# A graph layer with seven relations: where sums are stored and spread, and when first loads, moments and the last turns stand

## The chip, the cores and the metric

The kernel runs on one core of one Trainium2 chip. The metric is the device time of one execution in microseconds (us), smaller is better. Times in the profile count from the start of its span; one profiled execution gives all rows.

## The reference

Sixteen batches of 512 nodes with 128 features, and for each batch a full 512 x 512 matrix of edge weights. Cut to what matters:

```python
h = jnp.maximum(_layernorm(x, axis=-1), 0.0)
eye = jnp.zeros_like(A1) + jnp.eye(N)
shifted = jnp.roll(eye, 1, axis=0)
A_fwd = [adj, adj, shifted]
A_list = A_fwd + [jnp.swapaxes(a, 1, 2) for a in A_fwd] + [eye]     # seven relations
HW = jnp.einsum('bnf,rfo->rbno', h, W[:, :F]) + jnp.einsum('rd,rdo->ro', W_edges, W[:, F:])[:, None, None, :]
AHW = jnp.einsum('rbnm,rbmo->rbno', A, HW)
out = x + jnp.max(AHW, axis=0) + b
```

The term from W_edges is a constant row for each relation. Multiplied by the adjacency it becomes that constant times the sum of a row (or column) of the matrix; those are the sums that this change is about.

## The kernel before

The sixteen batches are numbered b = 2k + q, with k from 0 to 7 and q 0 or 1; most buffers exist twice, one for each q. A matrix of 512 x 512 lies in four chunks of 128 rows (C = 4). Each fp32 operand of a product is split in two, a rounded one (`_hi`) and the rest (`_lo`), and a product is three matmuls (L889 to L891: hi x hi, lo x hi, hi x lo).

For a batch the kernel does this:

- SyncE (the SP queue) loads x (`load_x`, `reload_x`), the adjacency (`a_sb`, by `load_a` for the first two batches and `reload_a` later), the last column block again in 32 x 32 blocks (`a_blocks`), and x in blocks (`xp_sb`), and stores the output (`store`).
- TensorE turns the adjacency (`turn_a`, into `at_ps`) and h (`turn_h`). ScalarE rounds both (`round_a`, L448, and `round_at`, L461) and sums the rows on the way (`accum_out=sums`). GpSimd makes `a_lo` (`split_a`, L360), VectorE `at_lo` (`split_at`, L673). The fourth chunk of the turned matrix is turned by VectorE from `a_blocks` (into `at_last`) from batch 2 on.
- VectorE makes the moments of x (`moments`, L631, and `mean_and_variance`, L636), GpSimd the reciprocal deviation, ScalarE h (`normalise`, four activations, L471), VectorE `h_hi`, GpSimd `h_lo`.
- TensorE forms h times the matrix (`fwd`) and times the turned one (`bwd`), and then the products with the seven weights (`eye` for the three relations without a matrix, numbers 2, 5 and 6; `along` for 0, 1, 3 and 4). Before an `along`, ScalarE fills its bank with the constant times the sums (`fill`, L506). VectorE joins the seven by maximum into `best` (`join`).
- The sums lie as columns, and the fill needs them as rows on every partition. So they are turned (`turn_sums` on VectorE, L660; for batches 0 and 1 by TensorE, L886, with the copy `take_sums`), stored to DRAM (`store_sums`, four small DMAs, L211; `store_first_sums`, L501) and read back to all partitions (`spread_sums`, one DMA, L219).

Each engine takes its own list of instructions in the order written; semaphores make one wait for another. Nothing is reordered. DMAs issued by ScalarE stand in ScalarE's list, those of SyncE in SyncE's. The loop of `later_batches` runs batches 2 to 13 in pairs; batches 0, 1, 14 and 15 are written out, so that the start and the end have orders of their own. `step(k, q, left)` does batch b, the rest of the batch before (`prev`) and the first part of the batch after (`ahead`). In batch 15 (`left` = 0) the end follows: the last fills, `bwd_hi`, `bwd_lo`, joins, turns and two half outputs (`store_half`). The last batch takes its bias by nodes (`last_bias`, L332), which GpSimd adds to x.

`fill` waits for the spread of its batch (`sums_spread`) and, in the step, for the join that frees its bank. `split_fwd` gives `fwd_lo`, for which the next batch's first product waits; `split_ht` gives `ht_lo`, for which its first `eye` waits.

## Time and profile before

| | us |
|---|---|
| three runs | 211.07, 211.66, 211.66 (median 211.66) |
| the profiled execution | 211.07 |
| its span, first to last instruction | 209.2 |
| TensorE busy (granted clock 1.000 of full speed, 2.4 GHz) | 202.4 |
| VectorE busy | 193.4 |
| ScalarE busy | 183.3 |
| GpSimd busy | 168.7 |

PE is TensorE, DVE VectorE, ACT ScalarE, POOL GpSimd, SP SyncE; with a q at the end (SPq, ACTq) it is the engine's own list of DMA issues. A timeline row has the start, the time it took, engine, line, operation, out<-in and a count; in brackets stands how long the engine had been idle before it, and what ended that. Matmuls are pipelined: a row of 0.39 us is followed by the next 0.23 us after its start, and the ends are modelled. Successive rows of VectorE and ScalarE overlap by up to a tenth.

### The profile page before, as it was taken

To read this page: it belongs to the slowest core of one execution; us is meant where nothing else is said; L and a number is where in the kernel's file an instruction comes from. 1 tells how busy PE (TensorE), PEld (TensorE's weight loads), DVE (VectorE), ACT (ScalarE), POOL (GpSimd) and SP (SyncE) were. 2 spreads that over 40 slices of the span, in tenths; PEclk is the share of its full clock that TensorE was granted. 3 is DMA by queue.
4 is the path that set the end of the run, shared out by engine and by line. 5 is a ranking of instruction groups with operands and counts; after the bars stand their busy time and mean duration, and the time that the engine had idled before them with its cause. 6 is when DMAs were issued, how large, how long until landed. Compare 5 with 4: busy or idle time off the path is not lost.

```text
span 209.2 us, 5004 instructions
## 1 busy us (share of the span) xinstructions
PE 202.4 (97%) x1003; PEld 165.8 (79%) x1003; DVE 193.4 (92%) x416; ACT 183.3 (88%) x453; POOL 168.7 (81%) x181
## 2 busy tenths in 40 slices
PE   7799999999999999999999999999999999999992
PEld 5678788788888888888888888888888888888871
DVE  4789879999999999999999999999999999989874
ACT  4778999898999989899998989999898999989560
POOL 1276979989797988979798897979899797989820
PEclk9999999999999999999999999999999999999999
DMA  6996979889799999899998989798888988038513
GB/s 211 339 301 136 158 170 256 153 278 177 228 249 173 298 173 275 156 311 176 273 197 238 261 189 259 140 307 155 244 197 207 280 179 236 17 91 163 145 29 77
DMA packets 117776, 42.38 MB, mean 203 GB/s; under 512 B 97287, under 2 KB 107527, under 8 KB 117767
## 3 DMA queue, kind: packets, MB, share of 16 engines
q1 hardware_dynamic: 113936, 33.64, 69.6%
q10 hardware_dynamic: 3831, 8.64, 13.8%
q14 instruction: 6, 0.05, 0.1%
q8 instruction: 3, 0.05, 0.1%
HBM read 38.00 MB, written 4.26 MB: 202 GB/s over the span
## 4 chain that ended last, share of the span: by engine, by line
PE 93%; DMA 3%; DVE 1%; ACT 1%; issue 1%; DVEq 0%
PE rel_ps L889 12%; PE rel_ps L891 12%; PE rel_ps L890 12%; PE at_ps L866 10%; PE bwd_ps L889 7%; PE fwd_ps L891 7%; PE fwd_ps L889 7%; PE bwd_ps L891 7%; PE fwd_ps L890 7%; PE bwd_ps L890 7%; PE turn_ps L874 3%; DMA a_sb<-in_adj 3%; DVE best L702 1%; ACT L585 0%; PE rel_ps L1034 0%
## 5 line engine op out<-in xcount | busy, mean ns | idle before, releaser
L360 POOL TENSOR_TENSOR a_lo<-a_sb,a_hi 128x512 fp32r<-128x512 f32 x61 | 77.8, 1297 | 19.8 <-ACT a_hi L448 19.8
L506 ACT ACTIVATE rel_ps<-sum_all,c_col 128x512 f32<-128x512 f32 (+1 forms) x63 | 42.0, 686 | 5.8 <-DVE best L702 4.2
L702 DVE TENSOR_TENSOR best<-rel_ps,best 128x512 f32<-128x512 f32 x62 | 42.4, 684 | 2.8 <-PE rel_ps L891 2.0
L448 ACT ACTIVATE a_hi<-a_sb 128x512 fp32r<-128x512 f32 x64 | 39.6, 635 | 1.9 <-DMA a_sb<-in_adj 1.9
L673 DVE TENSOR_TENSOR at_lo<-at_ps,at_hi 128x512 fp32r<-128x512 f32 x48 | 32.8, 685 | 3.3 <-ACT at_hi L461 3.0
L461 ACT ACTIVATE at_hi<-at_ps 128x512 fp32r<-128x512 f32 x48 | 28.4, 592 | 6.6 <-PE at_ps L866 6.6
L889 PE MATMUL fwd_ps<-at_hi,h_hi 128*128 128x512 f32 x64 | 26.6, 416 | 0.0
L889 PE MATMUL bwd_ps<-a_hi,h_hi 128*128 128x512 f32 x64 | 26.6, 415 | 0.0
L866 PEld LDWEIGHTS at_ps<-ident,a_sb 128*128 128x128 f32 x184 | 21.9, 141 | 5.0 <-issue 1.0
L866 PE MATMUL at_ps<-ident,a_sb 128*128 128x128 f32 x184 | 25.3, 272 | 0.2
L891 PE MATMUL fwd_ps<-at_hi,h_lo 128*128 128x512 f32 x64 | 25.3, 395 | 0.0
L891 PE MATMUL bwd_ps<-a_hi,h_lo 128*128 128x512 f32 x64 | 25.2, 394 | 0.0
L890 PE MATMUL fwd_ps<-at_lo,h_hi 128*128 128x512 f32 x64 | 25.1, 391 | 0.0
L890 PE MATMUL bwd_ps<-a_lo,h_hi 128*128 128x512 f32 x64 | 25.0, 391 | 0.0
L471 ACT ACTIVATE h_sb<-x_sb,shift,rstd 128x128 f32<-128x128 f32 x60 | 24.7, 486 | 0.0
L699 DVE SCALAR_TENSOR_TENSOR best<-rel_ps,c_col,best 128x512 f32<-128x512 f32 x32 | 23.8, 744 | 0.2
L375 POOL TENSOR_TENSOR xb_sb<-xp_sb,bias_sb 128x512 f32<-128x512 f32 x15 | 21.8, 1453 | 0.8 <-DMA xp_sb<-in_x 0.8
L382 POOL TENSOR_TENSOR o_sb<-turned,xb_sb 128x512 f32<-128x512 f32 x15 | 19.8, 1322 | 3.0 <-DVE turned L709 3.0
L368 POOL TENSOR_TENSOR h_lo<-h_sb,h_hi 128x512 fp32r<-128x512 f32 x15 | 19.5, 1297 | 1.3 <-DVE h_hi L667 1.3
L889 PE MATMUL rel_ps<-ht_hi,w_hi 128*128 128x512 f32 x48 | 19.2, 401 | 0.0
L891 PE MATMUL rel_ps<-ht_hi,w_lo 128*128 128x512 f32 x48 | 19.0, 396 | 0.0
L667 DVE CAST h_hi<-h_sb 128x512 fp32r<-128x512 f32 x15 | 18.0, 1200 | 1.0 <-ACT h_sb L471 1.0
(107 smaller groups left out, 472.8 us busy)
## 6 DMA issues: line engine op xcount, KB each, us to landing
a_sb<-in_adj SPq DMA_DIRECT2D x28, 512.0 KB, 4.4
sum_all<-sums_dram ACTq DMA_DIRECT2D x15, 512.0 KB, 5.0
x_sb<-in_x SPq DMA_DIRECT2D x16, 256.0 KB, 5.2
xp_sb<-in_x SPq DMA_DIRECT2D x60, 64.0 KB, 3.0
out<-o_sb SPq DMA_DIRECT2D x60, 64.0 KB, 4.9
a_blocks<-in_adj SPq DMA_DIRECT2D x56, 64.0 KB, 2.3
a_sb<-in_adj SPq DMA_DIRECT2D x6, 256.0 KB, 5.9
sums_dram<-sum_rows ACTq DMA_DIRECT2D x52, 1.0 KB
```

Source lines behind the costliest of these rows:

```text
L360: pool.tensor_tensor(a_lo[q][:, j, :], a_sb[q][:, j, :], a_hi[q][:, j, :].bitcast(fp32), ALU.subtract).then_inc(a_lo_ready[j], 1)
L448: act.activation(a_hi[q][:, j, :], a_sb[q][:, j, :], ACT.Copy, accum_out=sums[q][:, j:j + 1]).then_inc(a_hi_ready[j], 1)
L461: act.activation(at_hi[q][:, i, :], at_from(b, i)[:], ACT.Copy, accum_out=sums[q][:, C + i:C + i + 1]).then_inc(at_hi_ready[i], 1)
L471: last = act.activation(h_sb[q][:, j, :], x_sb[q][:, j, :], ACT.Relu, bias=shift[q][:, j:j + 1], scale=rstd[q][:, j:j + 1])
L506: act.activation(to[:, cols], sum_all[q][:, 0 if r in FWD else 1, cols], ACT.Copy, scale=c_col[:, r:r + 1]).then_inc(after_it, 1)
L673: dve.tensor_tensor(at_lo[q][:, i, :], at_from(b, i)[:], at_hi[q][:, i, :].bitcast(fp32), ALU.subtract).then_inc(at_lo_ready[i], 1)
L699: dve.scalar_tensor_tensor(out=best[q][:], in0=held[:], scalar=c_col[:, r:r + 1], in1=best[q][:], op0=ALU.add, op1=ALU.max).then_inc(joine ...
L702: dve.tensor_tensor(best[q][:], held[:], best[q][:], ALU.max).then_inc(joined[r], 1)
L866: last = pe.transpose(at_from(b, i)[:, j * P:(j + 1) * P], a_sb[q][:, j, i * P:(i + 1) * P], ident[:])
L889: pe.matmul(out, w_hi_, m_hi, start=start, stop=False, skip_group_check=onto)
L890: pe.matmul(out, w_hi_, m_lo, start=False, stop=False, skip_group_check=onto)
L891: return pe.matmul(out, w_lo_, m_hi, start=False, stop=stop, skip_group_check=onto)
```

## The change

Eight edits of order; no instruction of the arithmetic is added or removed.

1. SyncE waits for the first slice of batch 0's adjacency (`a_loaded[0][0]`) before it goes on to batch 1's x and the weights.
2. SyncE's wait for the stored sums of batch 0 ahead of `load_a_blocks(1, 0)` is gone.
3. ScalarE, start: `round_a` of chunk 3 stands ahead of `round_at` of chunk 0; `spread_sums(0, 0)` stands one operation earlier.
4. ScalarE, batch 1: `store_first_sums(1)` stands inside the normalising of batch 2, after two of its four activations.
5. VectorE, batch 1: `moments` and `mean_and_variance` for batch 3 stand where the later batches have them.
6. The last batch's `store_sums` and `spread_sums` go from SyncE to ScalarE (both functions move into ScalarE's block), into its batch 15 step.
7. VectorE, batch 15: `turn_sums` stands behind `split_at` of chunk 3. ScalarE, end: the fill for relation 1 stands ahead of the one for relation 3 in `fwd_ps`.
8. SyncE, end: the output of batch 13 is stored before the bias by nodes is loaded.

```diff
@@ -204,22 +204,6 @@

             return nodes.rearrange("(c n) (g f) -> g n c f", n=Q, f=Q)

-        def store_sums(queue, k, q):
-
-            queue.wait_ge(sum_rows_ready, 2 * k + q + 1)
-            for g in range(G):
-                queue.dma_start(sums_dram[q][:, g * Q:(g + 1) * Q],
-                                sum_rows[q][g * Q:g * Q + S, :]).then_inc(sums_stored[q], 16)
-
-        def spread_sums(queue, k, q):
-
-            queue.wait_ge(sums_stored[q], 16 + G * 16 * k)
-
-            wait(queue, filled[BWD[1]], 2 * k + q - 1)
-            queue.dma_start(sum_all[q][:].rearrange("p t n -> p (t n)"),
-                            sums_dram[q].rearrange("s p -> (s p)").unsqueeze(0).to_broadcast([P, 2 * N])
-                            ).then_inc(sums_spread[q], 16)
-
         def store_half(queue, half):

             queue.wait_ge(half_out_ready[half], 1)
@@ -291,6 +275,8 @@
                 load_x(0, 0)
                 load_a(0, 0, 1)
                 load_a(0, 0, 3)
+
+                sp.wait_ge(a_loaded[0][0], 16)
                 load_x(0, 1)
                 load_w(EYE[:1], w_loaded)
                 load_w(EYE[1:], w_loaded)
@@ -300,8 +286,6 @@
                 load_w(BWD, w_rest_loaded)
                 reload_x(0, 0)
                 reload_a(0, 0)
-
-                sp.wait_ge(sums_stored[0], 16)
                 load_a_blocks(1, 0)
                 reload_x(0, 1)
                 load_by_blocks(bias_sb, bias, bias_loaded)
@@ -326,14 +310,11 @@
                 step(k, 0, True)
                 step(k, 1, True)
             step(PAIRS - 1, 0, False)
+            step(PAIRS - 1, 1, False)

             sp.wait_ge(a_lo_ready[0], B - 1)
             sp.wait_ge(a_turned[C - 2], B - 1)
             sp.dma_start(last_bias.rearrange("p (c o) -> p c o", o=O), by_nodes(bias)).then_inc(bias_by_nodes_loaded, 16)
-
-            store_sums(sp, PAIRS - 1, 1)
-            spread_sums(sp, PAIRS - 1, 1)
-            step(PAIRS - 1, 1, False)
             store(PAIRS - 1, 0)
             store_half(sp, 0)
             sp.wait_ge(out_stored[0], G * 16 * PAIRS)
@@ -468,6 +449,8 @@
                 wait(act, h_lo_ready, b - 1)
                 wait(act, h_turned, b - 1)
                 for j in range(C):
+                    if is_batch(b, 2) and j == C // 2:
+                        store_first_sums(1)
                     last = act.activation(h_sb[q][:, j, :], x_sb[q][:, j, :], ACT.Relu,
                                           bias=shift[q][:, j:j + 1], scale=rstd[q][:, j:j + 1])
                 last.then_inc(h_ready, 1)
@@ -499,6 +482,22 @@

                 act.wait_ge(sum_rows_ready, q + 1)
                 act.dma_start(sums_dram[q][:, :], first_sum_rows[q][:]).then_inc(sums_stored[q], 16)
+
+            def store_sums(k, q):
+
+                act.wait_ge(sum_rows_ready, 2 * k + q + 1)
+                for g in range(G):
+                    act.dma_start(sums_dram[q][:, g * Q:(g + 1) * Q],
+                                  sum_rows[q][g * Q:g * Q + S, :]).then_inc(sums_stored[q], 16)
+
+            def spread_sums(k, q):
+
+                act.wait_ge(sums_stored[q], 16 + G * 16 * k)
+
+                wait(act, filled[BWD[1]], 2 * k + q - 1)
+                act.dma_start(sum_all[q][:].rearrange("p t n -> p (t n)"),
+                              sums_dram[q].rearrange("s p -> (s p)").unsqueeze(0).to_broadcast([P, 2 * N])
+                              ).then_inc(sums_spread[q], 16)

             def fill(k, q, r, to, after_it, cols=slice(0, N)):

@@ -526,8 +525,8 @@
                 round_at(*ahead, 1)
                 act.wait_ge(c_ready, 1)
                 join_first(0, 0)
+                spread_sums(0, 0)
                 round_at(*ahead, 2)
-                spread_sums(act, 0, 0)
                 round_ht(*ahead)
                 round_at(*ahead, 3)
                 round_a(*ahead, 0)
@@ -555,10 +554,8 @@
                 if left:
                     ahead = after(k, q)
                     normalise(*ahead)
-                if second:
-                    store_first_sums(1)
-                elif left:
-                    store_sums(act, k, q)
+                if not second:
+                    store_sums(k, q)
                 act.wait_ge(joined[FWD[0]], b)
                 fill(*prev, BWD[0], rel_ps[BANK[BWD[0]]], filled[BWD[0]])
                 if second:
@@ -567,13 +564,14 @@
                 if left:
                     round_at(*ahead, 0)
                 else:
+                    spread_sums(k, q)
                     round_fwd(k, q)
                 if not second:
                     act.wait_ge(joined[FWD[1]], b)
                     fill(*prev, BWD[1], rel_ps[BANK[BWD[1]]], filled[BWD[1]])
                 if left:
                     round_at(*ahead, 1)
-                    spread_sums(act, k, q)
+                    spread_sums(k, q)
                     round_ht(*ahead)
                     round_fwd(k, q)
                     for j in range(C):
@@ -600,9 +598,8 @@
             for j in range(C):
                 normalise_chunk(j)
             round_a(0, 0, 2)
-            round_at(0, 0, 0)
             round_a(0, 0, 3)
-            for i in range(1, C):
+            for i in range(C):
                 round_at(0, 0, i)
             round_ht(0, 0)
             first_step()
@@ -612,10 +609,10 @@
             k, q = PAIRS - 1, 1
             act.wait_ge(joined[BWD[0]], B - 1)
             fill(k, q, FWD[0], rel_ps[BANK[FWD[0]]], filled[FWD[0]])
+            act.wait_ge(joined[BWD[1]], B - 1)
+            fill(k, q, FWD[1], rel_ps[BANK[FWD[1]]], filled[FWD[1]])
             act.wait_ge(fwd_lo_ready, B)
             fill(k, q, BWD[0], fwd_ps, filled[BWD[0]])
-            act.wait_ge(joined[BWD[1]], B - 1)
-            fill(k, q, FWD[1], rel_ps[BANK[FWD[1]]], filled[FWD[1]])
             round_bwd(k, q)
             act.wait_ge(joined[EYE[2]], B)
             fill(k, q, BWD[1], rel_ps[BANK[EYE[2]]], half_filled, slice(0, HALF))
@@ -732,11 +729,8 @@
                 prev = before(k, q)
                 if not is_batch(b, 1):
                     split_at(k, q, 2)
-                    if not left:
-                        turn_sums(k, q)
                     split_at(k, q, 3)
-                    if left:
-                        turn_sums(k, q)
+                    turn_sums(k, q)
                 split_bwd(*prev)
                 join(k, q, EYE[1])
                 if left:
@@ -744,7 +738,6 @@
                     turn_a_blocks(*ahead)
                 join(*prev, FWD[0])
                 if is_batch(b, 1):
-                    moments(k + 1, q)
                     take_sums()
                     join(*prev, FWD[1])
                 if left:
@@ -755,14 +748,14 @@
                     split_at(*ahead, 0)
                 else:
                     split_fwd(k, q)
-                if left > 1 and not is_batch(b, 1):
+                if left > 1:
                     moments(k + 1, q)
                 join(*prev, BWD[0])
                 if left > 1:
                     dve.wait_ge(bn_done, b + 3)
                 if left:
                     split_at(*ahead, 1)
-                if left > 1 and not is_batch(b, 1):
+                if left > 1:
                     mean_and_variance(q)
                 if left:
                     split_fwd(k, q)
@@ -771,8 +764,6 @@
                     split_ht(*ahead)
                 else:
                     turn_best(*prev)
-                if is_batch(b, 1):
-                    mean_and_variance(q)
                 join(k, q, EYE[2])
                 if left:
                     turn_best(*prev)
```

In the rows of order below, names of semaphores stand in brackets with the number of the buffer or relation; `joined6` is the join of relation 6.

ScalarE in batch 1, from the normalising of batch 2 to its at_hi; before:

```order
L471 ACTIVATE h_sb<-x_sb,shift,rstd 128x128 [waits h_lo_ready,h_turned,shift_ready,x_loaded0]
L471 ACTIVATE h_sb<-x_sb,shift,rstd 128x128 x3
L501 DMA sums_dram<-first_sum_rows 8x128 [waits sum_rows_ready]
L506 ACTIVATE rel_ps<-sum_all,c_col 128x512 [waits sums_spread0,joined0]
L506 ACTIVATE rel_ps<-sum_all,c_col 128x512 [waits sums_spread0,joined1]
L461 ACTIVATE at_hi,sums<-at_ps 128x512 [waits sum_rows_ready,fwd_done,a_turned0]
L461 ACTIVATE at_hi,sums<-at_ps 128x512 [waits sum_rows_ready,fwd_done,a_turned1]
```

and after:

```order
L454 ACTIVATE h_sb<-x_sb,shift,rstd 128x128 [waits h_lo_ready,h_turned,shift_ready,x_loaded0]
L454 ACTIVATE h_sb<-x_sb,shift,rstd 128x128
L484 DMA sums_dram<-first_sum_rows 8x128 [waits sum_rows_ready]
L454 ACTIVATE h_sb<-x_sb,shift,rstd 128x128 x2
L505 ACTIVATE rel_ps<-sum_all,c_col 128x512 [waits sums_spread0,joined0]
L505 ACTIVATE rel_ps<-sum_all,c_col 128x512 [waits sums_spread0,joined1]
L442 ACTIVATE at_hi,sums<-at_ps 128x512 [waits sum_rows_ready,fwd_done,a_turned0]
L442 ACTIVATE at_hi,sums<-at_ps 128x512 [waits sum_rows_ready,fwd_done,a_turned1]
```

The DMA with its wait for `sum_rows_ready` has two activations ahead of it instead of four, and two behind it.

VectorE in batch 1, from the moments or the copy of the sums to ht_lo of batch 2; before:

```order
L631 BN_STATS stats<-x_sb 128x6 [waits x_loaded1]
L631 BN_STATS stats<-x_sb 128x6 x3
L651 COPY first_sum_rows<-rel_ps 8x128 [waits sums_turned]
L702 TENSOR_TENSOR best<-rel_ps,best 128x512 [waits joined0,rel_done1]
L667 CAST h_hi<-h_sb 128x512 [waits bwd_done,fwd_done,h_ready]
L673 TENSOR_TENSOR at_lo<-at_ps,at_hi 128x512 [waits fwd_done,at_hi_ready0]
L702 TENSOR_TENSOR best<-rel_ps,best 128x512 [waits joined1,rel_done3]
L673 TENSOR_TENSOR at_lo<-at_ps,at_hi 128x512 [waits fwd_done,at_hi_ready1,bn_done]
L685 TENSOR_TENSOR fwd_lo<-fwd_ps,fwd_hi 128x512 [waits fwd_hi_ready]
L702 TENSOR_TENSOR best<-rel_ps,best 128x512 [waits joined3,rel_done4]
L680 TENSOR_TENSOR ht_lo<-turn_ps,ht_hi 128x512 [waits rel_done6,ht_hi_ready]
L636 BN_AGGR mean_var<-stats 128x2 x4
```

and after:

```order
L648 COPY first_sum_rows<-rel_ps 8x128 [waits sums_turned]
L699 TENSOR_TENSOR best<-rel_ps,best 128x512 [waits joined0,rel_done1]
L664 CAST h_hi<-h_sb 128x512 [waits bwd_done,fwd_done,h_ready]
L670 TENSOR_TENSOR at_lo<-at_ps,at_hi 128x512 [waits fwd_done,at_hi_ready0]
L628 BN_STATS stats<-x_sb 128x6 [waits x_loaded1]
L628 BN_STATS stats<-x_sb 128x6 x3
L699 TENSOR_TENSOR best<-rel_ps,best 128x512 [waits joined1,rel_done3]
L670 TENSOR_TENSOR at_lo<-at_ps,at_hi 128x512 [waits fwd_done,at_hi_ready1,bn_done]
L633 BN_AGGR mean_var<-stats 128x2 x4
L682 TENSOR_TENSOR fwd_lo<-fwd_ps,fwd_hi 128x512 [waits fwd_hi_ready]
L699 TENSOR_TENSOR best<-rel_ps,best 128x512 [waits joined3,rel_done4]
L677 TENSOR_TENSOR ht_lo<-turn_ps,ht_hi 128x512 [waits rel_done6,ht_hi_ready]
```

The moments moved from ahead of the copy of the sums to behind at_lo chunk 0, and the mean and variance from behind ht_lo to ahead of fwd_lo.

ScalarE in batch 15 and at the end; before:

```order
L506 ACTIVATE rel_ps<-sum_all,c_col 128x512 [waits sums_spread0,joined2]
L506 ACTIVATE rel_ps<-sum_all,c_col 128x512 [waits sums_spread0,joined0]
L485 ACTIVATE fwd_hi<-fwd_ps 128x512 [waits rel_done1,fwd_done]
L506 ACTIVATE rel_ps<-sum_all,c_col 128x512 [waits sums_spread0,joined1]
L506 ACTIVATE rel_ps<-sum_all,c_col 128x512 [waits sums_spread1,joined3]
L506 ACTIVATE fwd_ps<-sum_all,c_col 128x512 [waits sums_spread1,fwd_lo_ready]
L506 ACTIVATE rel_ps<-sum_all,c_col 128x512 [waits sums_spread1,joined4]
L491 ACTIVATE bwd_hi<-bwd_ps 128x512 [waits rel_done4,bwd_done]
```

and after:

```order
L505 ACTIVATE rel_ps<-sum_all,c_col 128x512 [waits sums_spread0,joined2]
L490 DMA sums_dram<-sum_rows 8x32 [waits sum_rows_ready]
L490 DMA sums_dram<-sum_rows 8x32 x3
L505 ACTIVATE rel_ps<-sum_all,c_col 128x512 [waits sums_spread0,joined0]
L498 DMA sum_all<-sums_dram 128x1024 [waits filled4,sums_stored1]
L468 ACTIVATE fwd_hi<-fwd_ps 128x512 [waits rel_done1,fwd_done]
L505 ACTIVATE rel_ps<-sum_all,c_col 128x512 [waits sums_spread0,joined1]
L505 ACTIVATE rel_ps<-sum_all,c_col 128x512 [waits sums_spread1,joined3]
L505 ACTIVATE rel_ps<-sum_all,c_col 128x512 [waits sums_spread1,joined4]
L505 ACTIVATE fwd_ps<-sum_all,c_col 128x512 [waits sums_spread1,fwd_lo_ready]
L474 ACTIVATE bwd_hi<-bwd_ps 128x512 [waits rel_done4,bwd_done]
```

Four stores and the spread, each with its wait, stand ahead of fwd_hi and of the three fills of batch 15 that use `sums_spread1`.

## Rows read from the trace of the kernel before

**Rows 1.** The page, busy time by engine: us, share of the span, instructions.

```profile
PE 202.4 (97%) x1003; PEld 165.8 (79%) x1003; DVE 193.4 (92%) x416; ACT 183.3 (88%) x453; POOL 168.7 (81%) x181
```

**Rows 2.** Timeline of the start (start us, us, engine, operation), one line of landings.

```profile
2.26 0.43 SPq L235 DMA_DIRECT2D x_sb<-in_x  x1
...
3.76 2.03 SPq L249 DMA_DIRECT2D a_sb<-in_adj  x4
...
4.13 0.63 ACT L448 ACTIVATE a_hi<-a_sb 128x512 fp32r<-128x512 f32 x1 [1.88 <-DMA a_sb<-in_adj]
...
DMA to landing us min/median/max: 3.0/5.8/6.3
...
12.72 1.25 DVE L673 TENSOR_TENSOR at_lo<-at_ps,at_hi 128x512 fp32r<-128x512 f32 x2
...
13.52 0.63 PE L866 MATMUL at_ps<-ident,a_sb 128*128 128x128 f32 x4
```

**Rows 3.** Waits on the DMA queues of SyncE: us in total, times, longest.

```profile
SPq L239 <- DMA sums_dram<-first_sum_rows: 3.9, 1, 3.9
```

**Rows 4.** Timeline, SyncE and TensorE around the turn of batch 3.

```profile
31.86 0.90 SPq L268 DMA_DIRECT2D a_sb<-in_adj  x2
...
37.47 0.40 PE L891 MATMUL rel_ps<-fwd_hi,w_lo 128*128 128x512 f32 x1
37.97 1.06 PE L866 MATMUL at_ps<-ident,a_sb 128*128 128x128 f32 x8
```

**Rows 5.** Timeline of batch 1: ScalarE, its queue, VectorE and TensorE.

```profile
24.95 1.65 ACT L471 ACTIVATE h_sb<-x_sb,shift,rstd 128x128 f32<-128x128 f32 x4
26.18 0.32 ACTq L501 DMA_DIRECT2D sums_dram<-first_sum_rows  x1
...
25.88 0.26 DVE L651 COPY first_sum_rows<-rel_ps 8x128 f32<-8x128 f32 x1
...
28.54 0.69 DVE L673 TENSOR_TENSOR at_lo<-at_ps,at_hi 128x512 fp32r<-128x512 f32 x1 [1.20 <-ACT at_hi L461]
...
31.54 0.68 DVE L680 TENSOR_TENSOR ht_lo<-turn_ps,ht_hi 128x512 fp32r<-128x512 f32 x1
...
32.85 0.39 PE L889 MATMUL rel_ps<-ht_hi,w_hi 128*128 128x512 f32 x1
```

**Rows 6.** Timeline of VectorE in batch 2: moments, then mean and variance.

```profile
40.21 0.86 DVE L631 BATCH_NORM_STATS2 stats<-x_sb 128x6 f32<-128x128 f32 x4
...
42.17 0.36 DVE L636 BATCH_NORM_AGGREGATE mean_var<-stats 128x2 f32<-128x6 f32 x4
```

**Rows 7.** Timeline of the last batch, VectorE and GpSimd.

```profile
192.43 0.21 DVE L660 STREAM_TRANSPOSE sum_rows<-sums 128x32 f32<-128x32 f32 x1
192.56 1.63 DVE L673 TENSOR_TENSOR at_lo<-at_last,at_hi 128x512 fp32r<-128x512 f32 x1
...
188.59 5.05 POOL L360 TENSOR_TENSOR a_lo<-a_sb,a_hi 128x512 fp32r<-128x512 f32 x4 [1.19 <-ACT a_hi L448]
```

**Rows 8.** The last sums: timeline of SyncE; spreads issued, with us to landing.

```profile
192.66 1.33 SPq L211 DMA_DIRECT2D sums_dram<-sum_rows  x4
194.88 0.36 SPq L219 DMA_DIRECT2D sum_all<-sums_dram  x1
...
sum_all<-sums_dram ACTq DMA_DIRECT2D x15, 512.0 KB, 5.0
sum_all<-sums_dram ACTq DMA_DIRECT2D x1, 512.0 KB, 4.0
```

**Rows 9.** ScalarE in the timeline, and the chain that ended last.

```profile
198.68 0.69 ACT L506 ACTIVATE rel_ps<-sum_all,c_col 128x512 f32<-128x512 f32 x1 [0.70 <-DVE best L702]
...
201.42 0.61 ACT bwd_hi L491
```

**Rows 10.** Timeline of SyncE at the end, and the issue of the bias.

```profile
195.37 2.19 SPq L244 DMA_DIRECT2D out<-o_sb  x4
...
a_sb<-in_L_gnn_b SPq DMA_DIRECT2D x1, 256.0 KB, 2.8
```

## The prediction, made before the changed kernel ran

> **What bounds the kernel now.** I read the page's busy shares first: TensorE has matmuls in flight for 97% of the span [rows 1]. Then its own rows in the timeline: from about 13.5 us to the last product it issues one matmul after another, and the only clear hole in that stretch stands in batch 2 [rows 4]. So work moved on the other engines costs nothing while it stays ahead of TensorE, and every stall put into TensorE's stream stays in the time to the end. Three places can change the time: the start, the joint of batches 1 and 2 (24 to 38 us), and the last 15 us.
>
> The profiled execution took 211.07 us, 1.87 us more than its span of 209.2 us. The three runs shown have a median of 211.66 us, so this execution was the quicker kind. I work out a difference on its trace and add it to the median.
>
> **The start.** SyncE now waits for the first slice of the adjacency before it issues batch 1's x. ScalarE uses that slice at 4.13 us, and the x issue stood at 2.26 us, so what follows on SyncE is issued 1.9 us later. The last of the four loads of batch 1's adjacency, issued at about 5.3 us in the group from 3.76 us, goes to about 7.2 us. With the slowest landing of this stretch, 6.3 us, it is there at 13.5 us, and TensorE turns that batch at 13.52 us [rows 2]. Cost nothing, with no margin at the bad end; the median landing (5.8) leaves 0.5 us. Nor is there a gain: that turn waits for at_lo chunk 2, which VectorE begins at 12.72 us [rows 2], behind ScalarE and the first layer norm, and neither the arrival of the slices nor the swap of a_hi and at_hi in ScalarE's start moves it. The swap lets GpSimd's a_lo start one ScalarE operation earlier and at_hi chunk 0 come one later; both are ahead of 13.52 us. The spread of batch 0's sums is issued one operation earlier and nobody waited for it.
>
> What SyncE gets back is its wait of 3.9 us for the stored sums [rows 3]. The block loads follow that much earlier, and after the next wait (for h) everything runs about 1.6 us earlier, the 3.9 less what that wait takes back. It reaches one row: the two reloads of batch 3's adjacency, issued from 31.86 us. TensorE turns that batch at 37.97 us; the product before it, issued at 37.47 us, would have let it go at 37.70 us [rows 4]. **Gain: 0.27 us**, between 0 and 0.27.
>
> **Batch 1, ScalarE.** The store of batch 1's sums moves from behind the four normalising activations to the middle of them. ScalarE takes its queue in order, so the third and fourth activation, two fills, both at_hi and the a_hi of batch 2 stand behind the store's wait. The four take 1.65 us from 24.95 us, 0.39 us apart and 0.48 us each, so the third started at 25.73 us and the second ends at 25.82 us. The sums are copied by VectorE from 25.88 us for 0.26 us, and the store was issued at 26.18 us for 0.32 us [rows 5]. With the moments moved away the copy can be a tenth earlier. So the store goes out at 26.05 us, and the third activation starts at about 26.38 us. ScalarE has no idle time from there to the a_hi, so **0.65 us** goes to at_hi chunk 0, and with it to VectorE, which had waited 1.20 us for it at 28.54 us [rows 5].
>
> **Batch 1, VectorE.** The moments and the mean and variance now stand behind that wait and ahead of ht_lo, as they do in batch 2, where they take 0.86 and 0.36 us, each less the 0.08 us by which VectorE's rows overlap: 0.78 + 0.28 us [rows 6]. Before, the moments were done ahead of the wait. So ht_lo, 31.54 + 0.68 us, comes 0.65 + 0.78 + 0.28 = 1.71 us later, at 33.93 us. TensorE takes it at 32.85 us [rows 5]: **1.10 us** of stall with the handing over, part of it already at fwd_lo, for which batch 2's first product waits. The other 0.6 us lie in the slack that ht_lo had. If ScalarE loses nothing at the store, the stall is 0.45 us, the low end; if the store goes out no earlier than before, it is 1.24 us. Batch 3's adjacency is then early anyhow, so the 0.27 us come off: net +0.83 us after batch 2. From there on the order is that of before, and TensorE has no slack in which to make it up.
>
> **The end.** (a) VectorE turns the last sums after at_lo chunk 3 instead of before it. In the trace the turn starts at 192.43 us for 0.21 us, and that at_lo, at 192.56 us, takes 1.63 us, where the one of [rows 5] takes 0.69 us; it ends at 194.19 us, 0.6 us after GpSimd's four a_lo (188.59 + 5.05 us) are through [rows 7]. I take the same again: sums ready at 194.3 us, not 192.64 us. (b) The four stores and the spread go from SyncE to ScalarE. The stores took 1.33 us, and the spread followed 0.89 us after their end [rows 8]: stores from 194.35 to 195.68 us, spread at 196.57 us, not 194.88 us. On ScalarE that wait holds the last fwd_hi a little, which is used only in batch 15's own products, 4 us later. (c) The last spread from ScalarE's queue, with output stores beside it as now, landed after 4.0 us [rows 8]. So it lands at 200.57 us.
>
> The first fill that needs it stood at 198.68 us, waiting for VectorE and not for the landing. Three fills, then bwd_hi at 201.42 us, which lies on the chain that ended last [rows 9]. Fills of 0.69 us follow each other at 0.62 us, so bwd_hi is at 200.57 + 1.86 = 202.43 us: **+1.01 us**. It would be free up to a landing at 201.42 - 1.86 = 199.56 us, so the bounds are 0 and, with the page's median landing of 5.0 us [rows 8], 2.0 us. I stay with 4.0, the nearest in time and queue. The swap of the second and third fill costs nothing: both stand ahead of bwd_hi. bwd_lo, the last joins and the output follow bwd_hi one to one.
>
> The bias by nodes moves behind the four output stores of batch 13, which go out from 195.37 us for 2.19 us. Issued at 197.56 us, it lands 2.8 us later at 200.4 us [rows 10]. Two of GpSimd's wide operations later, at 1.26 us each (a quarter of 5.05), batch 14's output is ready at 202.9 us, and four more stores of 2.2 us are out by 205.2 us. The last halves leave from the chain of [rows 9], later still. Free.
>
> **Sum:** -0.27 + 1.10 + 1.01 = +1.84 us. 211.07 + 1.84 = 212.9 us for an execution like the profiled one, 211.66 + 1.84 = **213.5 us** as median.
>
> **Rivals.** *VectorE gets there first.* GpSimd's fourth a_lo starts at 188.59 + 3 x 1.26 = 192.37 us, and the moved at_lo can start at 192.37 to 192.43 us [rows 7]. If it is first, it takes 0.69 us, the sums are ready at 193.2 us, stored by 195.5 us, and the spread goes out behind the fill that ScalarE waits with, at about 195.95 us. Landing at 199.95 us, end +0.4 us, sum +1.23 us: 212.9 us. For it: a tie. Against: the one row there is. Chance 0.20. The Trainium skill, SBUF — State Buffer, section "SBUF: two separate sides", says that the port pair these two engines share is held by whichever starts first for its whole instruction, and the other blocks; the trace agrees, with 1.63 us for a held one.
>
> *Late landing.* With 5.0 us, the median of the fifteen spreads from ScalarE [rows 8], the end is 1.0 us later still: 214.5 us. Against: those ran among heavy loads, and the end is quiet. Chance 0.13. The Trainium skill, DMA: Bandwidth & Descriptors, section "Anatomy of one DMA — SWDGE (gpsimd) path", puts some 2 us on each transfer, mostly the receipt of the write; by that, the last of the four stores, issued at 195.35 us, would be through at 197.35 us and not 196.57 us, an estimate that would give 214.3 us.
>
> *Batch 1 is covered.* VectorE's 1.20 us of idle time takes up more than I think, and ScalarE's store costs nothing. Alone that gives 211.66 - 0.27 + 1.01 = 212.4 us (0.12), and with the first rival 211.66 - 0.27 + 0.4 = 211.8 us (0.10), which is no change.
>
> *Not slower.* The mechanism is SyncE's earlier reload in front of batch 3, worth 0.27 us: 211.4 us. It decides if ht_lo is ready by 32.85 us and the spread lands by 199.56 us. For it: the hole of rows 4 is real. Against: the sums above put both past their points. Chance 0.05.
>
> **Numbers.** My forecast has 0.40. Faster and slower mean by over 0.3% (0.6 us), about what a measurement here can tell from no change. Slower holds my forecast, the first two rivals and the 212.4 us: 0.85. The 211.8 us and most of the last case are the same: 0.13; faster keeps 0.02. The range of 212.0 to 214.7 us leaves out the cases below 212 us (0.15) and the far end of the late landing (0.05).
>
> **What would show it.** In the profile after: ScalarE idle for 0.6 us inside the four normalising activations near 26 us; VectorE's ht_lo ending near 33.9 us and a hole in TensorE's stream at the first product of batch 2; none ahead of batch 3's turn. At the end, in a frame shifted by 0.8 us: the turn of the sums behind an at_lo of 1.6 us, ScalarE's first fill of the last batch waiting for the DMA, and bwd_hi 1 us past its place. I am wrong if TensorE runs from batch 1 into batch 2 without a hole, or if that fill still waits for VectorE.

## The result, and the profile after

The changed kernel takes 215.09 us (median of 6 runs, 214.43 to 215.61), the kernel before beside it 211.38 us (6 runs, 211.05 to 212.32). The ratio is 1.0171, with a 95% interval of 1.0143 to 1.0200: slower, by 3.7 us. The forecast was 213.5 us, and its range ended at 214.7 us. The sign was right; 1.84 us were forecast, about half of it. The profiled executions took 214.69 and 211.07 us, 3.62 us apart, so the two traces hold nearly all of the difference.

TensorE is still the engine that is busy nearly all the time. This is the page's first part, the counterpart of [rows 1]:

```profile
PE 203.8 (96%) x1003; PEld 165.4 (78%) x1003; DVE 195.0 (92%) x416; ACT 182.8 (86%) x453; POOL 168.2 (79%) x181
```

Since next to no slack takes anything up in TensorE's stream, the shift of its rows against the kernel before is a running account: how much later a row stands than its counterpart there. How much the shift grows between two marks is what that stage costs; the shift that a kernel already has at the mark ahead of a stage I call its frame, and take off its rows there. I read the shift at five marks: the turn of batch 1's adjacency (13.52 us before), the turns of h of batches 2, 4 and 15 (27.79, 51.04 and 185.07 us), and the first product of the last BWD relation, which takes bwd_hi (202.90 us). In the changed kernel they stand at 13.61, 28.41, 53.16, 187.17 and 206.52 us. The shift grows by

```
stage             growth, us    forecast, us
start                +0.09           0
batch 0              +0.53           0
joint (1 to 3)       +1.50         -0.27 + 1.10
batches 4 to 15      -0.02           0
end                  +1.52         +1.01
sum                  +3.62         +1.84
```

**Batch 0.** The timeline, SyncE, ScalarE and its queue, then TensorE, in us from the start of the span:

```profile
11.58 3.15 SPq L223 DMA_DIRECT2D a_blocks<-in_adj  x4
...
13.21 0.36 ACTq L484 DMA_DIRECT2D sums_dram<-first_sum_rows  x1
...
16.96 2.11 SPq L223 DMA_DIRECT2D bias_sb<-in_L_gnn_b  x4
...
18.23 0.36 ACTq L498 DMA_DIRECT2D sum_all<-sums_dram  x1
18.63 0.60 ACT L442 ACTIVATE at_hi<-at_ps 128x512 fp32r<-128x512 f32 x1 [0.50 <-DMA sums_dram<-first_sum_rows]
...
20.75 0.47 PE L880 MATMUL rel_ps<-ht_hi,w_hi 128*128 128x512 f32 x1 [0.35 <-issue]
...
23.08 1.30 ACT L505 ACTIVATE rel_ps<-sum_all,c_col 128x512 f32<-128x512 f32 x2 [0.18 <-DMA sum_all<-sums_dram]
```

With its wait gone [rows 3], SyncE sends the four block loads 4.4 us earlier. The small store of the sums, issued at 13.21 us among them, is through only at about 18.2 us; before, issued at 13.10 us, it had released SyncE at 16.00 us. ScalarE, which has inherited the wait, stands for 0.50 us, and TensorE's first EYE product of batch 1, which stood at 20.14 us before, is at 20.75 us: in this execution that is the whole 0.53 us. The fills then wait for the spread as well, for 0.18 us, which costs nothing more here; in other kernels below the loss comes at that wait.

**The joint.** ScalarE, its queue, VectorE and GpSimd, as in [rows 5]:

```profile
25.55 0.86 ACT L454 ACTIVATE h_sb<-x_sb,shift,rstd 128x128 f32<-128x128 f32 x2
...
26.64 0.28 ACTq L484 DMA_DIRECT2D sums_dram<-first_sum_rows  x1
26.97 0.88 ACT L454 ACTIVATE h_sb<-x_sb,shift,rstd 128x128 f32<-128x128 f32 x2 [0.56 <-DVE first_sum_rows L648]
...
29.68 0.69 DVE L670 TENSOR_TENSOR at_lo<-at_ps,at_hi 128x512 fp32r<-128x512 f32 x1 [0.50 <-ACT at_hi L442]
...
33.72 0.68 DVE L677 TENSOR_TENSOR ht_lo<-turn_ps,ht_hi 128x512 fp32r<-128x512 f32 x1
...
36.17 1.74 DVE L670 TENSOR_TENSOR at_lo<-at_last,at_hi 128x512 fp32r<-128x512 f32 x1
...
36.07 3.00 POOL L341 TENSOR_TENSOR a_lo<-a_sb,a_hi 128x512 fp32r<-128x512 f32 x2
```

and TensorE with SyncE's reloads, the counterpart of [rows 4]:

```profile
28.45 0.92 SPq L252 DMA_DIRECT2D a_sb<-in_adj  x2
...
33.41 0.47 PE L880 MATMUL fwd_ps<-at_hi,h_hi 128*128 128x512 f32 x1 [0.48 <-issue]
...
34.65 0.49 PE L880 MATMUL rel_ps<-ht_hi,w_hi 128*128 128x512 f32 x1 [0.30 <-DVE ht_lo L677]
...
39.62 1.03 PE L857 MATMUL at_ps<-ident,a_sb 128*128 128x128 f32 x8
...
43.23 0.50 PE L880 MATMUL rel_ps<-bwd_hi,w_hi 128*128 128x512 f32 x1
...
50.09 0.50 PE L880 MATMUL rel_ps<-fwd_hi,w_hi 128*128 128x512 f32 x1
```

The store splits the four activations, and ScalarE stands for 0.56 us. VectorE's ht_lo starts at 33.72 us, 2.18 us later than before; of these the shift that came with batch 0 is 0.6 us. The EYE product stood at 32.85 us: its shift is 1.80 us, 1.2 us more than at the turn of batch 2, and 0.7 us of these are there already at the first product (33.41 us, 32.06 us before). Behind this hole and the two later ones another 0.1 us goes each (the next product follows after 0.33 or 0.34 us, not 0.23 us). Ahead of batch 3's turn the hole is gone: 39.39 us for the product before it and 39.62 us for the turn, 0.23 us where it was 0.50 us. Then come two holes that the forecast did not have, at 43.23 us (the shift goes from 1.62 to 1.93 us) and at 50.09 us (1.94 to 2.12 us).

**The end.** Timeline, the counterpart of [rows 7 to 9]:

```profile
194.49 1.79 DVE L670 TENSOR_TENSOR at_lo<-at_last,at_hi 128x512 fp32r<-128x512 f32 x1
196.21 0.20 DVE L657 STREAM_TRANSPOSE sum_rows<-sums 128x32 f32<-128x32 f32 x1
...
196.44 1.31 ACTq L490 DMA_DIRECT2D sums_dram<-sum_rows  x4
...
198.68 0.35 ACTq L498 DMA_DIRECT2D sum_all<-sums_dram  x1
...
203.21 1.30 ACT L505 ACTIVATE rel_ps<-sum_all,c_col 128x512 f32<-128x512 f32 x2 [2.90 <-DMA sum_all<-sums_dram]
...
205.07 0.58 ACT L474 ACTIVATE bwd_hi<-bwd_ps 128x512 fp32r<-128x512 f32 x1
```

The chain that ended last (start, us, what) now runs over the store and the spread, where it ran over none of them before:

```profile
197.44 1.22 DMA sums_dram<-sum_rows
198.68 4.45 DMA sum_all<-sums_dram
203.84 0.67 ACT rel_ps L505
204.51 0.61 ACT fwd_ps L505
205.12 0.53 ACT bwd_hi L474
```

### The profile page after: what moved, and what is told of

The parts are those of the page before. It is cut to its first block, busy times and chain, and to the rows that moved or that the text cites. A ratio compares the mean times of both kernels' runs of the same rounds, so it can differ in the third digit from the quotient of the medians.

```text
span 212.9 us, 5004 instructions
## 1 busy us (share of the span) xinstructions
PE 203.8 (96%) x1003; PEld 165.4 (78%) x1003; DVE 195.0 (92%) x416; ACT 182.8 (86%) x453; POOL 168.2 (79%) x181
## 4 chain that ended last, share of the span: by engine, by line
PE 78%; DVE 6%; issue 4%; ACT 4%; DMA 4%; ACTq 1%; POOL 1%; DVEq 0%; POOLq 0%
PE rel_ps L880 11%; PE rel_ps L882 10%; PE rel_ps L881 10%; PE at_ps L857 9%; PE fwd_ps L880 6%; PE fwd_ps L882 6%; PE fwd_ps L881 6%; PE bwd_ps L882 6%; PE bwd_ps L880 6%; PE bwd_ps L881 5%; PE turn_ps L865 3%; DVE best L699 2%; DMA sum_all<-sums_dram 2%; DMA x_sb<-in_x 1%; ACT rel_ps L505 1%
## 5 line engine op out<-in xcount | busy, mean ns | idle before, releaser
L664 DVE CAST h_hi<-h_sb 128x512 fp32r<-128x512 f32 x15 | 18.8, 1254 | 1.8 <-ACT h_sb L454 1.7
```

## The experiments

Times differ between runs of one kernel by more than a part of this change is worth, above all through the start (the first mark stood between 13.5 and 16.6 us): the first loads land at different times, and in the latest one, u_store1, TensorE's products also followed each other after 0.43 us up to 12.9 us, and after 0.23 us from 14 us on. So each kernel is read by the growth of its shift from mark to mark, which leaves the start out, and by its time as well. The growths are of one profiled execution each; where a stage has nothing changed, they lie within 0.12 us of zero. Each was timed beside the kernel before: 211.25 us for the first four, 211.72 us for d_wait to b_reload, 211.35 us for u_store1 to u_queue, 212.18 us for the last two, where one of its seven executions took 410 us and hardly moves the median.

```
kernel       us      ratio (95%)             batch 0  joint    end
changed    215.09  1.0171 (1.0143-1.0200)   +0.53   +1.50   +1.52
u_spread0  215.45  1.0196 (1.0173-1.0218)   +1.01   +1.54   +1.52
u_wait     214.34  1.0143 (1.0118-1.0169)   +0.13   +1.52   +1.47
u_joint    213.32  1.0100 (1.0075-1.0125)   +0.88   -0.29   +1.35
u_end      213.84  1.0110 (1.0084-1.0135)   +1.77   +1.53   +0.02
d_wait     212.44  1.0023 (0.9993-1.0053)   +0.40   -0.29   +0.02
w_mid      215.58  1.0185 (1.0140-1.0230)   +1.11   +1.52   +1.36
u_swap     215.00  1.0151 (1.0109-1.0193)   +1.02   +1.51   +1.56
b_reload   211.12  0.9970 (0.9945-0.9995)   +0.12   -0.29   +0.02
u_store1   214.85  1.0148 (1.0096-1.0200)   +0.45   +0.85   +1.42
u_moments  214.13  1.0137 (1.0075-1.0198)   +0.67   +0.22   +1.54
u_turn     215.05  1.0144 (1.0076-1.0212)   +1.11   +1.52   +0.64
u_queue    214.65  1.0160 (1.0108-1.0212)   +0.60   +1.52   +1.06
w_spread   214.62  1.0124 (1.0087-1.0160)   +0.00   +1.54   +1.36
e_hold     216.47  1.0196 (1.0149-1.0242)   +1.12   +1.48   +0.33
```

### What batch 0 pays for

**u_spread0** puts the spread behind at_hi again:

```diff
-                spread_sums(0, 0)
                 round_at(*ahead, 2)
+                spread_sums(0, 0)
```

> The changed kernel with one line put back: ScalarE's spread of batch 0's sums stands behind at_hi chunk 2 of batch 1 again. Theory A (the spread now waits for a store that lands late, and holds that at_hi): TensorE's first EYE product of batch 1 comes back from 20.75 us to 20.1-20.3 us, the spread itself is issued at about 18.9-19.2 us, the time falls by 0.3 to 0.5 us against the changed kernel, to about 214.7 us. Rival B (the 0.5 us come from SyncE's new first wait and from the swap of a_hi and at_hi at the start): the product stays at 20.7 us and the time at 215.1 us.

Measured: the EYE product comes back in the frame, but the time does not fall. The loss moves to the fill:

```profile
23.77 1.30 ACT L505 ACTIVATE rel_ps<-sum_all,c_col 128x512 f32<-128x512 f32 x2 [0.86 <-DMA sum_all<-sums_dram]
```

Theory A falls in this form: who waits for the late store is no matter, as the spread lands late either way.

**u_wait** puts SyncE's wait back:

```diff
                 reload_a(0, 0)
+                sp.wait_ge(sums_stored[0], 16)
                 load_a_blocks(1, 0)
```

> The changed kernel with SyncE's wait for the stored sums of batch 0 put back ahead of the block loads, ScalarE's order left as changed. Theory A (the store lands late because the four block loads now run beside it): the store issued at 13.2 us lands at about 16.0 us as before, the spread goes out at about 17.5 us without holding ScalarE, the EYE product of batch 1 stands at 20.2 us, the time is 0.5 us below the changed kernel's, about 214.6 us. Rival C (the store is late for another reason, such as the adjacency loads of batch 1 that now end later): it still lands near 18.2 us and the time stays at 215.1 us.

Measured: the store, issued at 13.37 us, releases SyncE at 16.21 us, after 2.84 us and not 5.0. The spread goes out at 17.25 us, no fill waits, and the stage costs 0.13 us, as in b_reload (0.12 us), where nothing of the start is changed; so the other edits of the start cost nothing here. The growth falls by 0.40 us; the ratio falls from 1.0171 to 1.0143, 0.6 us, with intervals that overlap. So the growth is the evidence here, and not the time. Theory A's cause holds: the block loads make the store late.

```profile
16.21 1.95 SPq L223 DMA_DIRECT2D a_blocks<-in_adj  x4
```

**d_wait** is the kernel before with that wait removed and nothing else.

> The kernel before with one line gone: SyncE's wait for the stored sums of batch 0. After the first runs the theory is changed: what costs time behind batch 0 is when the spread of its sums lands (the first fill stood at 23.1, 23.6, 23.8 and 24.4 us in four kernels without this wait, and at 22.5 and 22.9 us in the two with it), since SyncE's block loads of bias and x now go out ahead of the spread or beside it. Theory F: here too the store lands near 18 us, the spread is issued after the bias loads have begun, the first fill waits for its landing until 23.1 to 24.4 us, TensorE has a hole of 0.5 to 1.4 us at the product it feeds; against that the 0.27 us ahead of batch 3 go. Time 211.5 to 212.4 us where the kernel before has 211.25 us. Rival G (the landing is late through something that the change adds elsewhere at the start): no hole behind batch 0, about 211.0 us.

Measured: both halves show. Batch 0 costs 0.40 us with the fill waiting for the DMA (24.24 us, in an execution that began 1.36 us late), and the hole ahead of batch 3 is gone (-0.29). The median is 0.7 us above that of before; the interval of the ratio includes no change. Rival G, which had no hole there, is out: the one line makes the fill wait. At 0.40 us it is the low end of what the kernels without the wait lose.

**w_mid** and **w_spread** hold SyncE later on: ahead of the bias loads, for the store (w_mid) or for the spread (w_spread).

```diff
                 reload_x(0, 1)
+                sp.wait_ge(sums_stored[0], 16)    # w_mid
+                sp.wait_ge(sums_spread[0], 16)    # w_spread
                 load_by_blocks(bias_sb, bias, bias_loaded)
```

> The changed kernel with SyncE's wait for the stored sums of batch 0 not ahead of the block loads of the adjacency but behind them, ahead of the bias loads. It parts two effects. If the store is late because the adjacency's four block loads run beside it, it still lands at 17.8 to 18.3 us. If the spread is late because of the bias and x block loads that go out ahead of it, it now lands 4.2 to 5.1 us after its issue, so the first fill stands at 22.5 to 23.1 us each time, and the stage of batch 0 costs 0.5 us at most: 214.3 to 215.0 us. Rival: the landing takes 5.3 us or more as in the kernels with a hole at the fill, and the time is 215.1 us or above.

> The changed kernel with SyncE's bias loads (and what stands behind them) held until the spread of batch 0's sums has landed; the four block loads of the adjacency still run beside the store. The store should land at 18.1 to 18.3 us as in the other kernels in which they do. Theory F (bias and x block loads beside the spread make its landing 4.9 to 6.3 us long): it now lands in 3 to 4.2 us, no fill waits, the stage of batch 0 costs 0.1 to 0.5 us: 214.5 us. Rival (the landing takes that long by itself, and what the missing wait costs is only the late issue): 5 us or more, stage of batch 0 +0.5 to +1.1 us, 215.0 us.

In w_mid, then in w_spread:

```profile
18.32 1.98 SPq L223 DMA_DIRECT2D bias_sb<-in_L_gnn_b  x4
18.33 0.40 ACTq L500 DMA_DIRECT2D sum_all<-sums_dram  x1
23.85 1.30 ACT L507 ACTIVATE rel_ps<-sum_all,c_col 128x512 f32<-128x512 f32 x2 [0.82 <-DMA sum_all<-sums_dram]
...
17.92 0.36 ACTq L500 DMA_DIRECT2D sum_all<-sums_dram  x1
22.33 2.60 SPq L223 DMA_DIRECT2D bias_sb<-in_L_gnn_b  x4
22.68 1.31 ACT L507 ACTIVATE rel_ps<-sum_all,c_col 128x512 f32<-128x512 f32 x2
```

Measured in w_mid: the store is through at 18.32 us, so the loads of batch 1's adjacency blocks and of x, without the bias loads, make it late. The bias loads begin with the spread, and it lands after 5.5 us, no better than the rest: the rival. In w_spread nothing is issued beside the spread; it goes out at 17.92 us and releases SyncE at 22.33 us, 4.4 us, and no fill waits. In the twelve other kernels without SyncE's wait ahead of the adjacency's blocks the fill that waits for it stands 4.9 to 6.5 us behind the spread's issue. Both parts are real. The store took 2.8 to 2.9 us in the three kernels with the wait; without it the spread, which follows the store, was issued 3.7 to 5.0 us after it, so 5.0 us is the late end. The spread is 0.5 to 2 us slower than in w_spread through the loads beside it. But the late landing by itself costs nothing: in u_wait the spread took 5.5 us too, and no fill waited, as it was issued 1.1 us earlier than in w_mid. From the store's issue to the first fill it is 9.4 to 9.5 us in the three kernels with the wait and in w_spread, and 9.6 to 11.1 us in the twelve.

**u_swap** takes back ScalarE's swap of a_hi and at_hi at the start.

> The changed kernel with ScalarE's at_hi chunk 0 ahead of a_hi chunk 3 again in batch 0. In the changed kernel TensorE's first forward product waits for at_lo chunk 0 at 11.2 to 11.4 us, and batch 1's adjacency is turned at 13.61 to 13.80 us in five profiles, against 13.52 us before. Theory H (the swap makes that 0.1 to 0.3 us): the wait at 11.2 us is gone and the turn stands at 13.5 us. Rival I (SyncE's first wait and the chance of the first landings make it): the turn stays at 13.6 to 13.8 us. Time 214.8 to 215.1 us either way, as the landing of the spread moves it more.

Measured: the wait of TensorE's first forward product is gone (2.80 us behind the first product, where 3.13 us stood), yet the turn of batch 1 came at 13.96 us, in an execution whose first product was 0.34 us late. b_reload, without any change at the start, has that turn at 13.77 us. So the swap moves the forward product by 0.33 us and nothing behind it that I can show, and the start's 0.1 to 0.3 us look like the scatter of the first landings.

### The joint

**u_joint** undoes both edits of batch 1, **u_store1** only the store's place, **u_moments** only VectorE's order.

```diff
-                    if is_batch(b, 2) and j == C // 2:    # u_store1, u_joint
-                        store_first_sums(1)
...
                 if is_batch(b, 1):
+                    moments(k + 1, q)    # u_moments, u_joint
                     take_sums()
...
+                if is_batch(b, 1):    # u_moments, u_joint
+                    mean_and_variance(q)
                 join(k, q, EYE[2])
```

> The changed kernel with the store of batch 1's sums behind the four normalising activations again and VectorE's moments and mean and variance of batch 1 where they were. Theory A (the joint costs 1.2 us at TensorE's first products of batch 2, and VectorE stays behind afterwards, so that three more short stalls at 43 and 50 us, 0.6 us in all, are its debt too): TensorE has no hole between batches 1 and 2 and none at 43 and 50 us; 1.7 to 1.9 us less, about 213.3 us. Rival D (the later short stalls come from the moved transfers): the joint's 1.2 us go, the holes at 43 and 50 us stay, about 213.9 us.

> The changed kernel with the store of batch 1's sums behind the four normalising activations again, VectorE's order as changed. The joint (growth of the shift of TensorE's turns between batches 2 and 4) is +1.5 us in five kernels that have it whole and -0.29 us in three without it. By the slack model of the prediction, ht_lo then comes 0.78 + 0.28 = 1.06 us late against 0.61 us of slack: 0.45 us of stall, up to 0.4 us of debt behind it, the 0.29 us off: joint +0.2 to +0.6 us, time 213.8 to 214.2 us. Rival (the two edits each make half of the 1.8 us, without a shared slack): joint +0.6 to +0.7 us.

> The changed kernel with VectorE's moments and mean and variance of batch 1 where they were, the store in the midst of the normalising activations as changed. By the slack model ht_lo comes 0.65 us late against 0.61 us of slack: next to nothing, joint -0.3 to -0.1 us, time 213.3 to 213.5 us, as the kernel with both put back. Rival (each makes half): joint +0.6 us, time 214.2 us.

Measured: without both the growth is -0.29 us and all four holes are gone, also those at 43 and 50 us, so these are the debt of the joint (what VectorE stays behind after the stall, and passes on later): 1.50 + 0.29 = 1.79 us in all. The moments alone (u_store1) cost 0.85 + 0.29 = 1.14 us, the store alone (u_moments) 0.22 + 0.29 = 0.51 us, together 1.65 of the 1.79 us. Both lie above what I expected; the 0.14 us left over go to neither edit alone. In u_store1 the first stall itself is as the slack has it:

```profile
35.96 0.68 DVE L677 TENSOR_TENSOR ht_lo<-turn_ps,ht_hi 128x512 fp32r<-128x512 f32 x1
...
36.89 0.50 PE L880 MATMUL rel_ps<-ht_hi,w_hi 128*128 128x512 f32 x1 [0.30 <-DVE ht_lo L677]
```

That product is 4.04 us later than in the kernel before, in a frame of 3.53 us: a stall of 0.51 us where 0.45 us were expected. The rest is what comes after it: the slow start of the next product, the same meeting with GpSimd as in the changed kernel (at_lo 1.75 us), and a hole at 45.49 us. In u_moments that at_lo took 0.68 us, so the meeting comes with the moments. Its 0.5 us are a wait of 0.14 us at the product of ht_lo and three places where the next product follows 0.1 us late (33.83, 36.75 and 49.03 us). For these the slack model, which counts only the lateness of ht_lo, has no term.

### The end

**u_end** puts the whole end back but for the bias, **u_turn** only VectorE's turn, **u_queue** only the queue, **e_hold** holds the output stores of batch 13 behind the spread.

```diff
                     split_at(k, q, 2)
+                    if not left:    # u_turn, u_end
+                        turn_sums(k, q)
                     split_at(k, q, 3)
-                    turn_sums(k, q)
+                    if left:
+                        turn_sums(k, q)
...
             step(PAIRS - 1, 0, False)
+            store_sums(sp, PAIRS - 1, 1)    # u_queue, u_end
+            spread_sums(sp, PAIRS - 1, 1)
+            sp.wait_ge(sums_spread[1], 16 * PAIRS)    # e_hold
             step(PAIRS - 1, 1, False)
```

In u_queue and u_end ScalarE's own calls of the two functions for the last batch go; u_end has the old order of the fills as well.

> The changed kernel with the end as it was: the last sums turned ahead of at_lo chunk 3, their stores and spread on SyncE, the fill of BWD 0 ahead of FWD 1 (only the bias stays behind the stores of batch 13). Theory A (the end costs what lies between TensorE's last product of batch 15's BWD 0 and the steady shift, 1.5 us): the first fill of the last batch waits for VectorE and not for the DMA, the time is 1.5 us below the changed kernel's, about 213.6 us. Rival E (the end costs the 1.0 us of the forecast and the rest is noise of one execution): about 214.1 us.

> The changed kernel with the last sums turned ahead of at_lo chunk 3 again, their stores and spread still on ScalarE. Theory (in ScalarE's order the stores stand behind two fills that end at 196.39 us in the changed kernel, just when the late sums are there anyhow): the stores go out at most 0.1 us earlier, the end (growth of TensorE's shift from its last turn to its last BWD product) stays at 1.4 to 1.5 us, time 215.0 us. Rival (the sums' 1.7 us earlier turn goes through to the spread): end below 0.5 us, time 214.0 us.

> The changed kernel with the stores and the spread of the last sums on SyncE again, the sums still turned behind at_lo chunk 3. The spread should go out at nearly the same place of the frame, 196.4 to 196.6 us. Its landing took 4.37 to 4.54 us from ScalarE's queue in four kernels and 3.97 us from SyncE's in one. Theory J (the queue makes that difference): landing 4.0 us, end +0.9 to +1.1 us, time 214.5 us. Rival K (what runs beside it makes it): landing 4.4 to 4.5 us, end +1.4 to +1.5 us, time 215.0 us.

> The changed kernel with SyncE's four output stores of batch 13 held until the last spread has landed. The last landing took 4.4 to 4.6 us in the eight kernels where three of those stores are issued ahead of the spread, 3.97 to 4.14 us in the four where the spread goes out first (from SyncE), 4.08 us in one where it follows one or two of them (from ScalarE). Theory K (the output stores ahead of it make the difference, not the queue): landing 4.0 to 4.1 us from ScalarE's queue, end +1.0 to +1.1 us, time 0.4 us below the changed kernel's, 214.6 us. Theory J (the queue): landing 4.5 us, end +1.5 us, 215.0 us.

Measured in u_end: the end costs 0.02 us, so all of the 1.5 us is in the turn, the queue and the order of the fills, and the bias is free. The swap of the fills was not tried alone; three of them stand ahead of bwd_hi in either order. That the first fill would wait for VectorE was wrong, it waits for the DMA (202.32 us), but it lands soon enough: bwd_hi then waits for TensorE, as before. In u_turn the stores go out well ahead of the fill that I had taken for their gate:

```profile
196.97 0.69 ACT L505 ACTIVATE rel_ps<-sum_all,c_col 128x512 f32<-128x512 f32 x1
197.11 0.62 ACTq L490 DMA_DIRECT2D sums_dram<-sum_rows  x2
197.58 0.68 ACT L505 ACTIVATE rel_ps<-sum_all,c_col 128x512 f32<-128x512 f32 x1
197.76 0.66 ACTq L490 DMA_DIRECT2D sums_dram<-sum_rows  x2
...
200.12 0.35 ACTq L498 DMA_DIRECT2D sum_all<-sums_dram  x1
204.20 1.30 ACT L505 ACTIVATE rel_ps<-sum_all,c_col 128x512 f32<-128x512 f32 x2 [2.22 <-DMA sum_all<-sums_dram]
```

ScalarE's queue sends the first two at 197.11 us, while the fill runs. The turn is worth 1.52 - 0.64 = 0.9 us: my theory missed. In u_queue the spread goes out at the same 198.68 us as in the changed kernel, now from SyncE, and lands at 202.75 us: 4.07 us, end +1.06 us, as theory J has it. But e_hold shows that the queue isn't what made the landing long:

```profile
199.37 0.35 ACTq L499 DMA_DIRECT2D sum_all<-sums_dram  x1
...
202.69 1.96 SPq L228 DMA_DIRECT2D out<-o_sb  x4
202.75 1.30 ACT L506 ACTIVATE rel_ps<-sum_all,c_col 128x512 f32<-128x512 f32 x2 [1.75 <-DMA sum_all<-sums_dram]
```

From ScalarE's queue with no output store beside it the spread lands in 3.3 to 3.4 us, less than either theory gave. Ordered by what SyncE sent ahead of it: no store ahead but some right behind, 3.97 to 4.14 us (four kernels; at most 3.8 us in the kernel before, where its fill did not wait); one or two ahead, 4.08 us (u_turn); three ahead, 4.37 to 4.59 us (nine kernels, the changed one among them). No two kernels differ in the queue alone, so a small part of it is not excluded; what e_hold shows is that the output stores, with the bias behind them, make about 1.1 us of the 4.53. As a kernel e_hold is no gain: the held stores push the bias behind them, GpSimd gets it at 207.66 us, and the last output leaves at 212.19 us.

### A version that is faster

**b_reload** is the kernel before with SyncE's wait kept, and the two reloads of batch 3 ahead of x by blocks:

```diff
                 load_a_blocks(1, 1)
+                reload_a(0, 1)
                 load_xp(0, 1)
-                reload_a(0, 1)
```

> The kernel before with the two reloads of batch 3's adjacency issued ahead of the block loads of batch 1's x, which nobody needs before 38.8 us; the wait for the stored sums stays. Theory: the reloads go out near 29 us and not at 31.86 us, TensorE turns batch 3 at 37.70 us and not at 37.97 us, nothing else moves: 0.27 us less, 211.0 us where the kernel before has 211.25 us. Rival: the turn does not wait for the reloads, it stays at 37.97 us and the time at 211.25 us.

```profile
28.62 0.90 SPq L268 DMA_DIRECT2D a_sb<-in_adj  x2
```

Measured: the reloads go out at 28.62 us, not at 31.86 us; the joint's growth is -0.29 us, no other stage grows by more than 0.12 us, and the time is 211.12 us against 211.72 us, ratio 0.997 (0.9945 to 0.9995). The interval only just leaves out no change, and the trace accounts for 0.29 of the 0.6 us. It keeps the one gain of the change at none of its cost.

## Why the prediction fell short

- *TensorE has no slack from 13.5 us on, so stalls add up.* Right: 3.62 us between the traces is the sum of five growths, and batches 4 to 15 add -0.02 us.
- *SyncE's wait brings 0.27 us ahead of batch 3.* Right as a term: -0.29 us in u_joint, d_wait and b_reload.
- *"The spread of batch 0's sums is issued one operation earlier and nobody waited for it."* **This step failed.** I looked at the wait as a delay of SyncE's loads and asked only what they gain. It also kept four block loads away from a store of 2.8 us. In the changed kernel the store takes 5.0 us and the fill stands 4.9 us behind the spread's issue. Where the sum had nothing, that is 0.53 us in the changed kernel's profile and 0.40 to 1.77 us over those twelve kernels. [Rows 3] had SyncE waiting for that store; the question of what the loads do to it once they no longer wait was not put.
- *Batch 1, 1.10 us at ht_lo.* Right in its mechanism, 1.2 us, and partly by luck in its size: ht_lo came 1.56 us late in its frame and not 1.71, as ScalarE lost less at the store, but from its end to the product it is 0.25 us, where I had put 0.02. *"From there on the order is that of before, and TensorE has no slack in which to make it up."* **This step failed in size:** VectorE comes out of the joint late, at 36.17 us it meets GpSimd's a_lo and takes 1.74 us for an at_lo of 0.69 us, and the holes at 43.23 and 50.09 us with the slow next products are 0.6 us more. That the meeting with GpSimd makes those holes is argued; shown is that they go when both edits are undone. The joint is +1.50 us where +0.83 us were forecast.
- *The end.* The turn behind at_lo (1.79 us, forecast 1.63), the spread's place (198.68 us less the shift of 2.10 us is 196.58 us, forecast 196.57), the fill waiting for the DMA and the three fills after it are as forecast. **The term that was mis-sized is the landing:** 4.53 us, not 4.0 us. On its own queue the spread now goes out behind three output stores of batch 13, which followed it before; that was in the order of the queues and I passed over it. 0.5 us of the 1.52 us are this. The late landing of the second rival so came about half way. Its other part did not: the last of the four stores was through after 1.22 us, as in the chain above, and not after 2 us; the section of the Trainium skill that the rival names (DMA: Bandwidth & Descriptors, "Anatomy of one DMA — SWDGE (gpsimd) path") is on DMAs that GpSimd issues, and these came from ScalarE. The rule cited from the Trainium skill on the two engines' port (SBUF — State Buffer, "SBUF: two separate sides") holds here too, with 1.79 and 1.74 us; the rival built on VectorE being first did not come.
- *The bias moved behind the stores is free.* Right, with less room than I gave it: GpSimd had it at 204.38 us, 4.8 us after its issue, not 2.8 us, and the stores of batch 14 were out at 208.9 us, 1.2 us ahead of the last halves.
- The chances: I gave 0.05 to anything above 214.7 us, all of it to a late landing. The case that came, a wait whose second effect I had not priced, had no share.

## What to carry to other kernels

A wait in front of bulk loads can be there for what it keeps off the wires. Before it is removed, list every small transfer with a consumer that runs in that stretch, and price each with the loads beside it, not with the landing it had without them. An engine that is late by more than the stall it causes has a debt: follow it until its own idle time has paid it, here for more than a batch. And when a transfer changes its queue, ask what the old queue kept behind it.

## What the runs showed of the hardware that I had not expected

- A store of the sums (one DMA) took 2.84 us from issue to release in u_wait and 5.0 us in the changed kernel, with four block loads beside it. The 512 KB spread took 3.3 to 3.4 us at the end with no output store beside it, 4.0 to 4.6 us with output stores, 4.4 us at the start in w_spread; with the bias and x blocks beside it the profile's landing was 4.6 to 5.5 us in the three kernels with SyncE's wait and 4.8 to 6.4 us in the twelve without.
- ScalarE's queue issues a DMA while the activation ahead of it in program order is running: 197.11 us in a fill from 196.97 us on. What held a DMA in ScalarE's list was its semaphore, and then the activations behind it stood too (0.56 us in the joint).
- After three holes of the joint (34.65, 43.23 and 50.09 us) TensorE's second product follows the first by 0.33 or 0.34 us instead of 0.23 us, so these stalls cost 0.1 us each on top of the idle time that stands ahead of the first product. The same 0.34 us stand at a few products with no hole ahead of them (21.58 us in the kernel before, 49.03 us in u_moments), so what makes it is not shown.
